# Attention and expert kernel: V times output weights in row tiles ahead of the first K, other set-up work of rounds 0 and 1 in another order

## The diff under test

V times output weights (by_head) is made ahead of the first K in eight products of 32 rows and 128 columns each, four row tiles by two, from a transposed copy of the output weights; the mask of heads and its load are gone. The spread of W1's scales also stands ahead of the first K, and the turn of image 1 ahead of the transposes of the K weights. In round 0 the products through Wo come right behind K, the shifts of W1 ahead of the first G product, with a transpose in place of one product of each pair, and the turn of image 3 behind the third. VectorE adds bo right behind K's maxima. In round 1 the statistics stand behind the low part of M. A small copy on GpSimd marks W1's scales as done. Left out below: the declarations of the semaphores, and the two waits of the load queue on by_head_done, whose count goes from 2 to 1.

```diff
@@ -263,7 +263,7 @@
             return xs_in[0][:] if isinstance(t, int) and t < 4 else w_raw[:, 0].rearrange("p e h -> p (e h)")
 
         by_head = feat_most[:].rearrange("p (j n) -> p j n", j=2)
-        wout_by_head = xs_in[0][:].rearrange("p (j h c) -> p j h c", j=2, h=4)
+        woutT = xs_in[0][:, 0:LATENT]
         z1, z2, y = [banks(4, 2), banks(6, 2)], banks(0, 2), banks(2, 2)
 
         xs_loaded = [sem(f"xs_loaded{p}") for p in range(2)]
@@ -309,7 +309,6 @@
             sp.dma_start(small_sb[:], small).then_inc(small_loaded, 16)
             sp.dma_start(wqkv_sb[:], w_qkv.rearrange("(t p) c -> p t c", p=128)).then_inc(attn_w, 16)
             sp.dma_start(wout_sb[:], w_out).then_inc(attn_w, 16)
-            sp.dma_start(heads[:], heads_in).then_inc(attn_w, 16)
             sp.dma_start(bout_sb[:], b_out).then_inc(attn_w, 16)
             sp.dma_start(x_in[1], x[1]).then_inc(in_loaded[1], 16)
             sp.dma_start(bo_sb[:], bo).then_inc(expert_w, 16)
@@ -426,13 +425,8 @@
                 k_half(t, p, 1)
                 if at(t, 0):
 
-                    pe.wait_ge(copy1_done, 2)
-                    product_by_head(0)
-                    product_by_head(1)
-                    pe.wait_ge(wk_moved, 1)
-                    pe.wait_ge(first_cols_done, 1)
-                    spread_scales(p_chan, S1)
-                    pe.wait_ge(by_head_moved, 1)
+                    pe.wait_ge(expert_w, 6 * 16)
+                    shifts_through_wo()
                     turn_rows(-1, 3, p_e)
                     turn_x(2, 2, 1)
                 if at(t, 1):
@@ -470,18 +464,16 @@
                     wait(pe, copy2_done, t - 1)
                     add_m(q)
                 if at(t, 0):
-                    pe.wait_ge(expert_w, 6 * 16)
-                    shifts_through_wo()
+                    shift_weights()
                 add_g(t, r, 0)
                 turn_e(t, 3)
-                if at(t, 0):
-                    shift_weights()
-                    turn_x(3, 3, 1)
                 add_g(t, r, 1)
                 if at(t, IMAGES - 1):
                     pe.wait_ge(x1_done, IMAGES - 1)
                     turn(p_chan, lambda n: x_res[0][:, 128 * n:128 * (n + 1)]).then_inc(x1t_done, 1)
                 add_g(t, r, 2)
+                if at(t, 0):
+                    turn_x(3, 3, 1)
                 add_g(t, r, 3)
                 turn_rows(t, r, p_e)
 
@@ -492,12 +484,14 @@
                 pe.wait_ge(copy1_done, u)
                 turn(p_k, lambda n: x_in[k][:, 128 * n:128 * (n + 1)]).then_inc(tx_done, 1)
 
-            def product_by_head(j):
-
-                pe.wait_ge(w_centred, 1)
-                pe.wait_ge(wout_spread, j + 1)
-                pe.matmul((p_e, p_g)[j], wqkv_sb[:, 4 + j, :], wout_by_head[:, j].rearrange("p h c -> p (h c)"),
-                          start=True, stop=True).then_inc(by_head_done, 1)
+            def products_by_head():
+
+                for j in range(2):
+                    for h, bank in enumerate((p_tok[:, 0:BANK], p_tok[:, BANK:PIXELS], p_e, p_g)):
+                        rows_of_head = slice(HEAD_DIM * h, HEAD_DIM * (h + 1))
+                        mm = pe.matmul(bank[:, 128 * j:128 * (j + 1)], wqkv_sb[rows_of_head, 4 + j, :],
+                                       woutT[rows_of_head, 128 * j:128 * (j + 1)], start=True, stop=True)
+                mm.then_inc(by_head_done, 1)
 
             def heads_out():
 
@@ -540,10 +534,11 @@
             def shift_weights():
 
                 pe.wait_ge(scaled, 1)
+                pe.wait_ge(first_cols_done, 1)
                 for e in range(EXPERTS):
-                    pe.matmul(p_chan[:, 128 * e:128 * (e + 1)], minus_mean[:], w_raw[:, 0, e, :], start=True, stop=False)
-                    mm = pe.matmul(p_chan[:, 128 * e:128 * (e + 1)], cols[:, T1, e:e + 1].to_broadcast([128, 128]), ident[:],
-                                   start=False, stop=True)
+                    pe.transpose(p_chan[:, 128 * e:128 * (e + 1)], cols[:, T1, e:e + 1].to_broadcast([128, 128]), ident[:])
+                    mm = pe.matmul(p_chan[:, 128 * e:128 * (e + 1)], minus_mean[:], w_raw[:, 0, e, :], start=False, stop=True,
+                                   skip_group_check=True)
                 mm.then_inc(shift_done, 1)
 
             def shifts_through_wo():
@@ -575,6 +570,8 @@
                     else:
                         pe.wait_ge(xn_lo_done, t + 1)
                         pe.wait_ge(copy1_done, min(t + 3, IMAGES) if isinstance(t, int) else t + 3)
+                if at(t, 0) and j == 1:
+                    pe.wait_ge(by_head_moved, 1)
                 for n in range(2):
                     px = slice(BANK * n, BANK * (n + 1))
                     if at(t, 0) and (j, n) == (0, 1):
@@ -687,11 +684,13 @@
             pe.wait_ge(in_loaded[0], 16)
             turn_part(p_k, 128, lambda n: x_in[0][:, 128 * n:128 * (n + 1)], 4, CHUNKS).then_inc(tx_done, 1)
             keep_running(5)
-            pe.wait_ge(attn_w, 4 * 16)
+            pe.wait_ge(attn_w, 3 * 16)
             for j in range(2):
                 mm = pe.transpose(p_chan[:, BANK + 128 * j:BANK + 128 * (j + 1)],
                                   wout_sb[:, 128 * j:128 * (j + 1)], ident[:])
             mm.then_inc(wT_done, 1)
+            pe.wait_ge(in_loaded[1], 16)
+            turn(p_late, lambda n: x_in[1][:, 128 * n:128 * (n + 1)]).then_inc(tx_done, 1)
             pe.wait_ge(wk_centred, 1)
             for k in range(2):
                 mm = pe.transpose(p_chan[:, 128 * k:128 * (k + 1)], wqkv_sb[:, 2 + k, :], ident[:])
@@ -700,8 +699,14 @@
             for first in (0, 4):
                 turn_part(p_tok, 128, lambda n: norms[:, 2, RSTD, 0, n:n + 1].to_broadcast([128, 128]),
                           first, first + 4).then_inc(r0_spread, 1)
-            pe.wait_ge(in_loaded[1], 16)
-            turn(p_late, lambda n: x_in[1][:, 128 * n:128 * (n + 1)]).then_inc(tx_done, 1)
+            pe.wait_ge(wk_moved, 1)
+            pe.wait_ge(wout_turned, 1)
+            pe.wait_ge(scale1_done, 1)
+            spread_scales(p_chan, S1)
+            pe.wait_ge(copy1_done, 2)
+            pe.wait_ge(w_centred, 1)
+            pe.wait_ge(x0_scaled, 2)
+            products_by_head()
             rounds(pe, step)
 
             pe.wait_ge(g_moved, IMAGES)
@@ -804,7 +809,6 @@
                     move_rows(0, 0, p_e)
                 exp_half(t, p, 1)
                 if at(t, 0):
-                    move_by_head(1)
                     copy_x(2, 2)
                 if f:
                     act.wait_ge(x1t_done, t - 1)
@@ -869,18 +873,12 @@
                                                bias=norms[:, k, SHIFT, 1, n:n + 1], scale=norms[:, k, RSTD, 1, n:n + 1])
                 ins.then_inc(norm2_first, 1)
 
-            def move_by_head(j):
-
-                act.wait_ge(by_head_done, j + 1)
-                nc.scalar.copy(by_head[:, j], (p_e, p_g)[j]).then_inc(by_head_moved, 1)
-
-            def spread_wout(j):
-
-                act.wait_ge(wT_done, 1)
-                for h in range(4):
-                    ins = nc.scalar.activation(wout_by_head[:, j, h], p_chan[:, BANK + 128 * j:BANK + 128 * (j + 1)], ACT.Identity,
-                                               scale=heads[:, HEAD_DIM * h:HEAD_DIM * h + 1])
-                ins.then_inc(wout_spread, 1)
+            def move_by_head(k):
+
+                act.wait_ge(by_head_done, 1)
+                nc.scalar.copy(by_head.rearrange("p j (h o) -> p h j o", h=4)[:, 2 * k:2 * (k + 1)],
+                               (p_tok, p_late)[k].rearrange("p (h x) -> p h x", h=2)[:, :, 0:LATENT]
+                               .rearrange("p h (j o) -> p h j o", j=2)).then_inc(by_head_moved, 1)
 
             def move_rows(index, q, bank):
 
@@ -946,16 +944,17 @@
             nc.scalar.copy(x_tokens[0][:, 0:4, :], p_k[:, 0:BANK].rearrange("p (n c) -> p n c", c=C)).then_inc(x0_copied, 1)
             act.wait_ge(tx_done, 1)
             nc.scalar.copy(x_tokens[0][:, 4:CHUNKS, :], p_k[:, BANK:PIXELS].rearrange("p (n c) -> p n c", c=C)).then_inc(copy1_done, 1)
-            spread_wout(0)
+            act.wait_ge(wT_done, 1)
+            nc.scalar.copy(woutT, p_chan[:, BANK:BANK + LATENT]).then_inc(wout_turned, 1)
             act.wait_ge(wkT_done, 1)
             nc.scalar.copy(wkT_hi[:], p_chan[:, 0:LATENT]).then_inc(wk_hi_done, 1)
+            copy_x(1, 1, p_late)
             act.wait_ge(x0_scaled, 1)
             nc.scalar.copy(xn_hi[0][:, 0:BANK], x_in[0][:, 0:BANK]).then_inc(xn0_hi_done, 1)
             act.wait_ge(x0_scaled, 2)
             nc.scalar.copy(xn_hi[0][:, BANK:PIXELS], x_in[0][:, BANK:PIXELS]).then_inc(xn_hi_done, 1)
-            copy_x(1, 1, p_late)
-            spread_wout(1)
             move_by_head(0)
+            move_by_head(1)
             rounds(act, step)
 
             act.wait_ge(g_done, IMAGES)
@@ -1039,23 +1038,26 @@
```

(20 more changed lines are left out.)

## What the kernel has to compute

```python
x = x + conv(_ln_c(x))                  # linear attention, 8 heads of 32, 16 images of 128 x 1024
t = tokens(x)
t = t + ffn(_ln_t(t))                   # 8 experts, weighed by a softmax over the mean image
...
def conv(net):
    qkv = einsum('bchw,oc->bohw', net, w_qkv)             # q, k, v: 8 heads of 32 channels
    k = softmax(k, axis=-1)                               # over the 1024 pixels
    context = einsum('bhdn,bhen->bhde', k, v)
    out = einsum('bhde,bhdn->bhen', context, q)
    return einsum('blhw,cl->bchw', out, w_out) + b_out
def ffn(x, ...):
    w = softmax(mean(x, axis=0) @ Wr + br)
    h = relu(bn1(einsum('bfd,edh->bfeh', x, W1) + b1))
    h = relu(bn2(einsum('bfeh,ehk->bfek', h, W2) + b2))
    return einsum('bfed,fe->bfd', einsum('bfeh,ehd->bfed', h, Wo) + bo, w)
```

## Where the time went without the edit

| what | value |
| --- | --- |
| time, median of 3 runs | 778.53 us (777.77 to 779.61) |
| the profiled execution: time, span | 777.63 us, 775.8 us |
| PE (TensorE) busy | 758.4 us, 98% |
| PEld (weight load) busy | 621.3 us, 80% |
| DVE (VectorE) busy | 523.1 us, 67% |
| ACT (ScalarE) busy | 446.9 us, 58% |
| POOL (GpSimd) busy | 624.2 us, 80% |
| granted TensorE clock | 1.00 |

### Profiler output for the unedited kernel

The page is one execution under the profiler, slowest core; times in us unless marked ns, Lnnn a source line. Parts: engine busy times, 40 slices in busy tenths (PEclk is TensorE's granted clock), DMA queues, the critical chain, the costliest instruction groups (busy, mean ns, idle before and its releaser), DMA issues.

```text
span 775.8 us, 11887 instructions
## 1 busy us (share of the span) xinstructions
PE 758.4 (98%) x3871; PEld 621.3 (80%) x3871; DVE 523.1 (67%) x914; ACT 446.9 (58%) x633; POOL 624.2 (80%) x373
## 2 busy tenths in 40 slices
PE   7999999999999999999999999999999999999998
PEld 5788888887777788888888888888888888888886
DVE  6678888788977765666666565666656656666665
ACT  4677878777866655445455445544545554454553
POOL 6356888897776898888888888888888888888874
PEclk9999999999999999999999999999999999999999
DMA  7244545446330703213031130303303022130100
GB/s 226 109 166 161 186 148 190 151 175 219 126 121 32 272 25 112 81 55 135 0 135 69 67 135 0 135 33 102 130 5 135 27 108 90 45 135 1 54 28 28
DMA packets 27263, 80.59 MB, mean 104 GB/s; under 512 B 3120, under 2 KB 8152, under 8 KB 27232
## 3 DMA queue, kind: packets, MB, share of 16 engines
q1 hardware_dynamic: 27232, 80.20, 29.1%
HBM read 63.13 MB, written 17.06 MB: 103 GB/s over the span
## 4 chain that ended last, share of the span: by engine, by line
PE 68%; DVE 3%; POOL 2%; issue 1%; ACT 0%; POOLq 0%; DVEq 0%; ACTq 0%
PE psum L619 66%; DVE xn2T L1117 1%; POOL norms L1344 1%; POOL feat L1432 1%; DVE rawmax L1145 1%; PE psum L564 1%; DVE st L1109 0%; POOL route_all L1360 0%; POOLq L88 0%; POOL h_lo L1396 0%; PE psum L767 0%; PE psum L747 0%; DVE x_res L1067 0%; PE psum L597 0%; ACT h_hi L943 0%
## 5 line engine op out<-in xcount | busy, mean ns | idle before, releaser
L1155 DVE SCALAR_TENSOR_TENSOR h_lo<-psum,h_hi 128x1024 fp32r<-128x1024 f32 x128 | 156.7, 1224 | 191.7 <-ACT h_hi L924 191.5
L924 ACT ACTIVATE h_hi<-psum 128x1024 fp32r<-128x1024 f32 x128 | 131.7, 1029 | 237.7 <-PE psum L619 237.7
L1396 POOL TENSOR_TENSOR h_lo<-w_raw,h_hi 128x1024 fp32r<-128x1024 f32 x64 | 154.8, 2420 | 37.4 <-ACT h_hi L943 37.4
L619 PE MATMUL psum<-h_hi,w_hi 128*128 128x512 f32 x382 | 118.4, 391 | 1.9 <-ACT route_all L936 1.1
L1176 DVE SCALAR_TENSOR_TENSOR w_raw<-psum,minus_t,route_all 128x1024 f32<-128x1024 f32 x93 | 118.5, 1275 | 2.3 <-POOL h_lo L1396 2.3
L619 PE MATMUL psum<-h_lo,w_hi 128*128 128x512 f32 x382 | 119.0, 393 | 0.0
L619 PE MATMUL psum<-h_hi,w_lo 128*128 128x512 f32 x382 | 118.4, 391 | 0.0
L1396 POOL TENSOR_TENSOR xn_lo<-feat_most,xn_hi 128x1024 fp32r<-128x1024 f32 x31 | 74.6, 2407 | 34.2 <-ACT xn_hi L943 34.2
L619 PEld LDWEIGHTS psum<-h_hi,w_hi 128*128 128x128 f32 x382 | 71.4, 188 | 18.9 <-ACT route_all L936 1.3
L619 PEld LDWEIGHTS psum<-h_lo,w_hi 128*128 128x128 f32 x382 | 71.8, 188 | 15.6
L619 PEld LDWEIGHTS psum<-h_hi,w_lo 128*128 128x128 f32 x382 | 71.8, 188 | 15.2
(11 more groups left out here) (224 smaller groups left out, 1444.6 us busy)
## 6 DMA issues: line engine op xcount, KB each, us to landing
rows<-rows_scratch SPq DMA_DIRECT2D x16, 1024.0 KB, 7.3
x_res<-in_x SPq DMA_DIRECT2D x16, 512.0 KB, 4.3
x_scratch<-x_res SPq DMA_DIRECT2D x16, 512.0 KB, 2.7
xs_in<-x_scratch SPq DMA_DIRECT2D x16, 512.0 KB, 4.9
x_res<-x_scratch SPq DMA_DIRECT2D x16, 512.0 KB, 3.3
out<-x_res SPq DMA_DIRECT2D x15, 512.0 KB, 2.6
w_raw<-rows_scratch SPq DMA_DIRECT2D x11, 512.0 KB, 3.7
z_early<-in_x SPq DMA_DIRECT2D x8, 512.0 KB, 3.9
```

The costliest lines, as they stand in the source:

```text
L619: mm = pe.matmul(dst[:, px], w[:, which, e, :], part[:, px], start=first and w is w_hi and part is hi, stop=last and part is lo, skip_grou ...
L924: nc.scalar.activation(h1_hi[r][:], z1[r] if src is None else src, ACT.Relu).then_inc(h1_hi_done, 1)
L1155: nc.vector.scalar_tensor_tensor(out=h1_lo[r][:], in0=z1[r] if src is None else src, scalar=0.0, in1=h1_hi[r][:].bitcast(F32), op0=ALU.max ...
L1396: nc.gpsimd.tensor_tensor(h2_lo[r][:], h2w[r], h2_hi[r][:].bitcast(F32), ALU.subtract).then_inc(h2_lo_done, 1)
```

## A guess before measuring

TensorE, full from round 2 on, was taken to carry any earlier start of the second K to the end: 3.1 us gained, 0.3 given back, round 1 about zero, sum 2.8, so 775.7 us, range 774.7 to 777.7.

## On the chip

Run time stayed within half a per cent, down by 0.41%.

The time fell from 778.59 us (median of 20 runs, 777.25 to 780.38) to 774.87 us (median of 20 runs, 773.86 to 780.11). The ratio is 0.9959 with a 95% interval of 0.9950 to 0.9968, which is 3.2 us of 778.59, between 2.5 and 3.9; the two medians stand 3.7 us apart, since the spread of the runs is wide on this scale. The profiled execution took 774.67 us, with a span of 772.9 us against 775.8.

A forecast was written before the change was run, and what follows sets the result against it.

The forecast's parts named there:

- the start of round 1 decides and is carried: TensorE from round 2 on, busy 13.40 of 13.40 us: an earlier or later start of round 1 reaches the end almost unchanged.
- K of image 1 would start near 31.0: Start of round 1 on TensorE: the second K product moves from 34.10 to near 31.0, a gain of 3.1 us.
- the low part of image 1: VectorE in round 0: xn_lo, started at 31.95 before, was to run from about 29.65 to 30.9, just before the second K.
- The way of the rows hardly moved: Start of the chain that makes xn of image 1: the row broadcast was to hardly move; no size given.
- VectorE's addition to W1 gets ahead of the low part: VectorE in round 0: with shifts issued ahead, the addition, at 30.81 before, was to come before 29.6, ahead of xn_lo.
- taking 1.88 us of products by head from TensorE and dropping the 0.90 us wait for bo_full: TensorE in round 0: these two alone were to move the second K from 34.10 to about 31.3.
- TensorE was forecast to be ready near 29.5: TensorE before the second K: with the scale spread gone and cheaper weight shifts too, ready near 29.5, an estimate.
- 0.2 to 0.3 us would be given back before the first K: Prologue: an extra small GpSimd copy, the scale spread and eight small products before the first K cost 0.2 to 0.3 us.
- round 1 was to come out even: Round 1: later statistics start GpSimd's scaling some 0.4 us later, the low part of M comes earlier; net about zero.
- The way to end slower: Prologue: late image 1 or expert weight loads slip first K and row chain over 3 us, round 1 adds 0.5: about 779.3.

## Afterwards

### Why the prediction was right, and where its steps were off

The prediction was 775.7 us, in a range of 774.7 to 777.7; 774.87 us was measured. The main cause of the gain is that K of image 1, the first work of round 1, starts 3.06 us earlier (31.04 against 34.10). From the start of the first K to TensorE's last work ahead of the second (the transposes of the statistics' rows) it was 20.20 us and is 16.26, 3.94 less; the second K then waits for the low part of image 1, which VectorE makes. Rounds behind it are full on TensorE and carry the gain to the end.

The 3.94 us, from the starts in the two timelines: 2.81 are the products through Wo, 1.91 us of work, and the 0.90 us wait for bo_full, the sum with bo, that stood behind them; both are gone from between the transposes of exp(K) and the first G product. The products through Wo now run right behind the first K, in the place that the products by head (1.88 us) and the spread of W1's scales (1.04 us) left. Another 0.92 are the cheaper shifts of W1, and 0.3 were won ahead of the turn of image 2; what is left between these and the sum are tenths, most of them a wait of the last row transposes for GpSimd's power.

Right: that the start of round 1 decides and is carried. K of image 15 started 3.22 us earlier than before, and the span fell by 2.9 us.

Right: that K of image 1 would start near 31.0 (31.04), and that it would wait for the low part of image 1, which was forecast from about 29.65 to 30.9 and ran from 29.76 to 30.99. The way of the rows hardly moved, as forecast: GpSimd's scaling of image 1 started at 26.29 in place of 26.18.

Right in what came of it, with a reason that was not needed: the prediction said that VectorE's addition to W1 gets ahead of the low part because the shifts are issued ahead. The addition moved from 30.81 to 25.48. With the shifts put back behind the fourth transpose group it came at 27.28, still ahead of the low part; K stood at 31.07, and the kernel took 774.34 us. So 3.5 of the 5.3 us come from the rest of the change, and the 1.8 us of the early place only gave VectorE more idle time.

Half right: taking 1.88 us of products by head from TensorE and dropping the 0.90 us wait for bo_full was said to move K to about 31.3 by itself. These two cannot be counted apart. With the products and the spread of the scales ahead of the first K and nothing else, round 0 took 20.30 us and the kernel 0.13% more than before: TensorE sat 1.83 us waiting for the power on GpSimd, then lost 1.35 us to a granted clock that had fallen to 0.50, then waited 0.46 us for bo_full. (In that execution 2.1 us more were lost in round 13, with a second fall of the clock.) With the products through Wo put into that gap and bo added earlier on VectorE, round 0 took 17.34 us and K started at 31.02. What fills the gap is as much a part of the gain as what leaves the list. The order with the cheaper shifts, and with the products by head left behind K, was worth 1.16 us in round 0 and 1.5 us in the time.

Mis-sized: TensorE was forecast to be ready near 29.5; its list ended at 30.58. The 1.04 us of the spread of the scales left the list, but the turn of image 2 waits for the first exponential of K, which cannot come earlier than K and its maxima; TensorE sat idle 0.71 us there in place of 0.37. The last row transposes waited too, about 0.2 us for GpSimd's power, which ended at 30.24. So the spare time was 0.46 us and not 1.5. Putting the shifts back to two products used it up: K came 0.41 us later for 0.9 us of added work, held last by ScalarE's copy of image 3, which TensorE's turn of that image feeds. The Trainium skill (TensorEngine Tiling (Array Packing), Key Properties) says that different tiles of the array work independently and can load weights and multiply at the same time. The trace agrees for the products by head: 16 instructions over four row tiles took 0.73 us, where the 16 of the products through Wo, over all rows and with as many columns, took 1.91.

Not shown: that 0.2 to 0.3 us would be given back before the first K. It started 0.17 us later in the profile (14.04 against 13.87), 0.11 of it at GpSimd's power, which started at 9.28 in place of 9.17; but kernels with the same prologue as the whole change had their first K anywhere from 13.68 to 14.59.

Mis-sized: round 1 was to come out even. It took 0.30 us more (13.65 against 13.35). GpSimd's scaling of image 2 started 7.53 us into the round in place of 7.24, and TensorE waited 0.88 us in place of 0.25 for what ScalarE makes behind it, against about 0.35 us saved on the low part of M. With the statistics back in their old place the round took 13.36 us.

The way to end slower did not come about, though its first half happened. TensorE did wait 1.50 us for image 1, and the transposes of the K weights slid from 9.55 to 10.77, but the spread of the row statistics started at 10.99, as before (11.05), since it waits for GpSimd's power. The expert weights had landed when TensorE reached them at 17.02, with no wait at all.

Sum: 3.06 won at K of image 1 and 0.30 lost in round 1 make 2.8 us, as forecast. That the sum meets is in part luck: the 0.3 us was booked for the time before the first K, which the 3.06 us already contain, and was lost in round 1, which was booked at nothing. The profiled executions differ by 2.9 us in the span, and the times by 3.2 us (2.5 to 3.9). The rest is inside the interval.

What stays open is why the kernel without the transpose form and with late shifts, whose K of image 1 stands at 31.02 and whose round 0 is 0.34 us longer than that of the whole change, gained only 1.2 us in its runs. The kernel of the whole change with nothing but the old form of the shifts fell short too, by 1.2 us where its K came 0.41 later. Whether the old form costs something beyond round 0, no run separates.

### What to carry to other kernels

Work taken off a full engine pays only as far as the engine finds other work in its place: look which wait stands right behind the removed piece, and move something independent into it, here 1.91 us of products into a wait of 1.83. Count the spare time on the second path before adding gains: the second K waited 0.46 us for it here, so about half of the 0.9 us that the transposes save moved nothing. When one change has several parts, the place of one of them may be worth nothing; that shows only when it is put back alone.

### What the runs showed of the hardware that was not expected

The granted clock of TensorE fell behind gaps of about two microseconds. In the kernel with only the products and the spread moved ahead of the first K, after 1.83 us and 0.65 us of idle time close together, it was 0.50 of full speed, the lower of its two levels (1.2 GHz of 2.4), in the whole of the stretch from 20 to 22 us, and eight transposes took 1.94 us in place of 1.06. It fell again in round 13 of the same execution, to 0.50 from 194 to 196 us, after 2.28 us of idle time; at the same place the kernel before waited 1.66 us and another one 1.92, and their clock stayed at 1.00. The mean granted clock of that kernel was between 0.995 and 0.998 in each of its 12 runs, while 10 of the 30 runs of the kernel before beside it had 0.999 or 1.00. The clock goes with the spread of the runs elsewhere too: of the 20 runs of the whole change, the 13 with a mean of 0.999 or 1.00 took 774.7 us on average and the 7 with less 777.3. The clock also fell in one profile of a prologue (0.52 from 12 to 14 us) that shows 1.00 in the profile of the kernel before, though its code is the same there; the first K came 0.6 us later in it. The Trainium skill (TensorE: Matmul & The Clock Gate, What's actually happening) describes the lower level as the default, which activity lifts. These traces agree as far as they go: the clock fell after idle time and came back under load.
